# Message columns of an edge network moved from GpSimd's gathers to one-column copies by ScalarE and VectorE

## The chip, the cores and the metric

The kernel runs on one core of one Trainium2 chip. The metric is the device time of one execution in microseconds (us). The median of three runs of the kernel before is 7898.7 us (7895.71 to 7898.76).

## The reference, cut to what matters

Two layers of message passing over 12500 nodes with 96 features and 400000 edges (sorted by destination), each with 32 edge attributes:

```python
def _egnn_conv(x, src, dst, edge_attr, W_msg, W_edge, W_root, b):
    msg = x[src] @ W_msg + edge_attr @ W_edge
    agg = jax.ops.segment_max(msg, dst, num_segments=x.shape[0])
    agg = jnp.where(jnp.isneginf(agg), 0.0, agg)
    return agg + x @ W_root + b
...
c1 = leaky_relu(_egnn_conv(relu(layernorm(x)), ...first weights))
c2 = leaky_relu(_egnn_conv(c1, ...second weights))
return x + c2
```

All data are float32; `src` and `dst` are int32.

## The kernel before

**Node passes.** A first pass normalizes `x`, keeps the transposed features of all nodes in SBUF as `feat_t` (96 partitions and 12500 columns, one column per node, 50000 bytes on each partition), and writes the product `x @ W_msg` as a table of rows, `msg_table[0]`, to HBM. A middle pass gathers the segment ends of the first layer, makes the new `feat_t` and `msg_table[1]`; a last pass makes the output. The span less the busy and idle time of the edge gathers, 7903.6 - 5686.0 - 1855.4 = 362 us, lies in these passes and between them.

**Edge passes.** There are two, one for each layer. Edge `p * 3125 + e` belongs to partition `p`; a pass walks through 125 chunks of T = 25 columns (a column is 128 edges, one for each partition). Buffers form a ring of three chunks, and the loop body holds three chunks, `c` = 0, 1, 2; chunk `k = 3 i + c`. In each chunk:

- SP (`ids_loads`, `attr_loads`, `edge_store`) loads the source numbers `ids`, the numbers of one column once more onto one partition (`picks`), and the attributes, and stores the result `run` of an earlier chunk.
- GpSimd (POOL, `gather_edges`, L386) issues one indirect DMA for each of the first TG = 24 columns: 128 rows of `msg_table` into `rows`. It waits for `ids_loaded`, and for the slot of `rows` to be free (`msg_ready` of the chunk three earlier).
- The 25th column is not gathered as message rows. ScalarE (`pick`, L705) loads 32 node numbers at a time from `picks` into registers and copies, for each, the column `feat_t[:, node]` into `pick_t`; the 128 columns then go through a matmul with `W_msg`. It does 64 of them ahead of, and 64 behind, the copies of `pen` (L721, 25 penalties for each partition) and of the transposed attributes `attr_t` (L724, L726, L727).
- TensorE (`edge_pass`) transposes the attributes (L520), counts the edges per node with one-hot matmuls (`histogram`, first layer only, L507), and then adds for seven groups ("quads") of up to 4 columns the attribute product (L540), the gathered rows times the identity (L543) and, for the last column, the pick product (L548) in a PSUM bank. It waits for all gathers of the chunk ahead of the first group.
- VectorE makes the one-hot tiles (first layer only, L935 and L938) and then walks through the 25 columns with one running maximum each (L958), which waits for the group's `msg_ready`.

The picks as they are in the kernel before:

```python
for at in range(first, last, BATCH):
    act.load(ids_of, picks[0:1, c, at:at + BATCH])
    for n in range(BATCH):
        node = act.snap(ids_of[n], min_val=0, max_val=N - 1)
        ins = act.copy(pick_t[:, c, at + n:at + n + 1], feat_t[0:D, bass.ds(node, 1)])
```

Of the kernel before, what the change touches and what calls it, by code (L numbers as in the profile page):

```python
# [20 lines left out]

# [6 lines left out]
F32 = mybir.dt.float32  # L28
BF16 = mybir.dt.bfloat16
I32 = mybir.dt.int32  # L30
ACT = mybir.ActivationFunctionType
# [14 lines left out]
GT = 5  # L46
# [16 lines left out]
PICKED = 1  # L63
TG = T - PICKED
BATCH = 32
# [18 lines left out]

def freed_columns(g):
# [7 lines left out]
assert P * EPP == E and CHUNKS * T == EPP and LEFT > 0 and len(BANK_OF) == NQ and T % 4 == 1 and P % BATCH == 0  # L93

def build(nc, x, src, dst, edge_attr, w_msg, w_edge, w_root, bias, out):
    with ExitStack() as ctx:  # L97
# [12 lines left out]

        msg_table = [nc.dram_tensor(f"msg_table{l}", (N, D), F32).ap() for l in range(2)]
# [9 lines left out]
        src_columns = src.rearrange("(p k t) -> k t p", p=P, t=T)  # L121
# [4 lines left out]

        ident = sb("ident", [P, P])
# [19 lines left out]
        x_in = rows[0:NP, :, :].rearrange("p c n -> p (c n)")[:, 0:NR * GT * D].rearrange("p (b n) -> p b n", b=NR)  # L147
        node_in = sb("node_in", [P, NR, GT * D])
        msg_out = sb("msg_out", [NP, NR, GT * D])

        feat_t = sb("feat_t", [D + 1, N])
        feat_by_tile = feat_t[:, :].rearrange("d (p n) -> d n p", n=NODES)
        picks = sb("picks", [1, RING, PICKED * P], I32)
        pick_t = sb("pick_t", [D, RING, PICKED * P])
# [42 lines left out]
        ones_made = sem("ones_made")  # L197
        hot_made, hist_done, hist_added = sem("hot_made"), sem("hist_done"), sem("hist_added")
# [17 lines left out]
        class EdgePhase:  # L216

            def __init__(s, name):
                s.attr_loaded, s.ids_loaded = sems(name + "_attr_loaded", RING), sems(name + "_ids_loaded", RING)
                s.picks_loaded, s.picked = sems(name + "_picks_loaded", RING), sem(name + "_picked")  # L220
# [17 lines left out]

        def gathered_by(ph, last, c, t):

            return ph.last_gathered[t // 4] if last and c == LAST else ph.gathered[c]
# [10 lines left out]
        edges = [EdgePhase("edge0"), EdgePhase("edge1")]  # L253
# [5 lines left out]
        def _(sp):  # L259
# [16 lines left out]
            def ids_loads(ph, i, c):  # L276

                k = RING * i + c
                wait_slot(sp, ph.gathered[c], 16 * TG * i)
# [3 lines left out]
                with nc.allow_non_contiguous_dma(reason="one column of src on one partition"):  # L283
                    sp.dma_start(picks[:, c, :].rearrange("o (a p) -> o a p", p=P),
                                 src_columns[bass.ds(k, 1), TG:T, :]).then_inc(ph.picks_loaded[c], 16)
# [59 lines left out]
        def _(pool):  # L345
# [28 lines left out]
            def gather_edges(ph, table, tables_stored):  # L374
# [4 lines left out]
                def step(i, slots=RING, last=False):  # L379
                    for c in range(slots):  # L380
# [4 lines left out]
                        for t in range(TG):  # L385
# [40 lines left out]

            gather_edges(edges[0], msg_table[0], norm.stored)
# [8 lines left out]
        def _(pe):  # L436
# [74 lines left out]
            def edge_pass(ph, layer):  # L511
                def step(i, slots=RING, last=False):
                    for c in range(slots):
                        k = RING * i + c

                        pe.wait_ge(ph.attr_loaded[c], 16 * (i + 1))
                        wait_slot(pe, ph.copied, 3 * k)
                        for g, (t, n) in enumerate(QUADS):
                            into = turn_a if g < 4 else turn_b
                            tr = pe.transpose(into[0:n * DE, (g % 4) * P:(g % 4 + 1) * P],  # L520
                                              attr[:, c, t * DE:(t + n) * DE], ident[:, :])
                            if g in (3, NQ - 1):
                                tr.then_inc(ph.turned, 1)
# [4 lines left out]
                        one_by_one = last and c == LAST  # L528
                        if not one_by_one:
                            pe.wait_ge(ph.gathered[c], 16 * TG * (i + 1))  # L530
# [500 lines left out]
```

## Time and profile before

| | before |
|---|---|
| device time, median of 3 runs | 7898.7 us |
| device time of the profiled execution | 7905.36 us |
| span of the profiled execution | 7903.6 us |
| POOL busy | 5913.8 us (75%) |
| ACT busy | 3685.2 us (47%) |
| PE busy | 3542.4 us (45%) |
| DVE busy | 2892.3 us (37%) |
| DMA, mean share of the 16 engines / rate | 0.34 / 95 GB/s |

### The profile page before, as it was taken

What the parts mean: (1) busy time and instruction counts of PE and PEld (TensorE: products, weight loads), DVE (VectorE), ACT (ScalarE), POOL (GpSimd) and SP (SyncE); (2) the same over time, 40 slices, a digit from 0 to 9 for tenths busy, and PEclk for the clock granted to TensorE, in tenths of its full rate; (3) what the DMA queues carried; (4) which work ended last, traced back from release to release, by engine and by line L of the source; (5) the groups of instructions that cost most, each with busy time, mean ns of one, the idle gap of its engine ahead of it and who ended that gap; (6) DMA issues with size and microseconds to landing.
All of it is one profiled execution on the core that took longest, in us unless ns stands there. A gap on an engine that the chain in (4) does not pass through costs nothing. (4 is left out here: it accounts for less than half of the span.)

```text
span 7903.6 us, 123956 instructions
## 1 busy us (share of the span) xinstructions
PE 3542.4 (45%) x12882; PEld 2268.6 (29%) x12882; DVE 2892.3 (37%) x7095; ACT 3685.2 (47%) x33142; POOL 5913.8 (75%) x6254
## 2 busy tenths in 40 slices
PE   5454444544445444444644344343433434343343
PEld 4333333333333333333532222222222222222223
DVE  5544444444444444444322222222222222222222
ACT  4444444444444444444344444444444444444441
POOL 6777777777777777777777777777777777777776
PEclk9666666666666666666666666666666666666665
DMA  3333333333333333333323333333333333333333
GB/s 106 96 99 92 97 93 97 96 94 98 93 97 92 97 99 93 97 92 97 85 81 97 92 98 92 96 92 97 99 92 96 92 97 96 93 98 92 96 90 103
DMA packets 359316, 750.36 MB, mean 95 GB/s; under 512 B 182440, under 2 KB 195196, under 8 KB 326716
## 3 DMA queue, kind: packets, MB, share of 16 engines
q0 software_dynamic: 198528, 305.34, 17.6%
q1 hardware_dynamic: 150448, 422.60, 15.3%
q10 hardware_dynamic: 9612, 16.35, 0.7%
q14 instruction: 714, 5.85, 0.2%
q8 instruction: 14, 0.23, 0.0%
HBM read 422.02 MB, written 321.80 MB: 94 GB/s over the span
## 5 line engine op out<-in xcount | busy, mean ns | idle before, releaser
L386 POOL DMA_INDIRECT rows<-msg_table,ids x6000 | 5686.0, 948 | 1855.4 <-issue 1842.0
L705 ACT COPY pick_t<-feat_t 96x1 f32 x32000 | 3310.9, 191 | 2171.5 <-issue 2171.5
L958 DVE SCALAR_TENSOR_TENSOR run<-run,pen,bank 128x96 f32<-128x96 f32 x6250 | 1968.2, 315 | 4737.7 <-PE bank L543 4383.5
L540 PE MATMUL bank<-w_blocks,attr_t 128*128 128x384 f32 (+1 forms) x3500 | 1691.8, 571 | 3305.0 <-DMA rows<-msg_table,ids 3223.3
L540 PEld LDWEIGHTS bank<-w_blocks,attr_t 128*128 128x128 f32 (+1 forms) x3500 | 768.9, 234 | 3950.3 <-issue 3522.6
L543 PE MATMUL bank<-rows,ident 128*128 128x384 f32 x3000 | 1457.9, 573 | 0.0
L724 ACT COPY attr_t<-turn_a 128x512 f32<-128x512 f32 x250 | 146.5, 586 | 1724.6 <-PE turn_a L520 1724.6
L543 PEld LDWEIGHTS bank<-rows,ident 128*128 128x128 f32 x3000 | 695.7, 232 | 556.6 <-issue 286.2
L507 PE MATMUL spare_bank<-hot 128*125 128x100 bf16 x3125 | 362.8, 308 | 885.2 <-DVE hot L938 885.2
L507 PEld LDWEIGHTS spare_bank<-hot 128*125 128x125 bf16 x3125 | 342.6, 228 | 921.1 <-DVE hot L938 920.7
L935 DVE TENSOR_TENSOR hot<-iota_bank,node_p 128x3125 bf16<-128x3125 f32 x125 | 426.6, 3413 | 10.4 <-issue 10.3
L938 DVE TENSOR_TENSOR hot<-iota_bank,node_j 128x2500 bf16<-128x2500 f32 x125 | 344.0, 2752 | 0.0
L418 POOL DMA_INDIRECT node_in<-run_rows,end_ids x200 | 193.5, 968 | 65.9 <-issue 54.3
L520 PE MATMUL turn_a<-ident,attr 128*128 128x128 f32 x1000 | 151.6, 273 | 1.1 <-ACT msg_out L648 0.7
L473 PE MATMUL bank<-w_root,feat_t 97*125 97x96 f32 x400 | 100.3, 436 | 78.4 <-DVE node_in L837 78.4
L520 PE MATMUL turn_b<-ident,attr 128*128 128x128 f32 x750 | 123.4, 274 | 0.0
L520 PEld LDWEIGHTS turn_a<-ident,attr 128*128 128x128 f32 x1000 | 118.8, 148 | 1.6 <-ACT msg_out L648 0.9
L473 PEld LDWEIGHTS bank<-w_root,feat_t 97*125 97x125 f32 x400 | 95.2, 325 | 82.8 <-DVE node_in L837 82.7
L548 PE MATMUL bank<-w_msg,pick_t 96*128 96x96 f32 x500 | 115.4, 312 | 0.0
L462 PE MATMUL bank<-w_msg,feat_t 96*125 96x96 f32 x400 | 98.8, 433 | 1.4 <-ACT feat_t L638 1.4
L837 DVE TENSOR_TENSOR node_in<-node_in,bank 125x480 f32<-125x480 f32 x40 | 26.2, 654 | 199.1 <-DMA node_in<-run_rows,end_ids 199.1
L462 PEld LDWEIGHTS bank<-w_msg,feat_t 96*125 96x125 f32 x400 | 95.6, 326 | 2.6 <-issue 2.1
(96 smaller groups left out, 751.2 us busy)
## 6 DMA issues: line engine op xcount, KB each, us to landing
run_rows<-run SPq DMA_DIRECT2D x248, 1200.0 KB, 4.5
attr<-in_edge_attr SPq DMA_DIRECT2D x250, 400.0 KB, 3.3
rows<-msg_table,ids POOLq DMA_INDIRECT x6000, 2.5
msg_table<-msg_out ACTq DMA_DIRECT2D x40, 234.4 KB
out<-msg_out ACTq DMA_DIRECT2D x20, 234.4 KB
rows<-in_x SPq DMA_DIRECT2D x20, 210.0 KB
msg_out<-in_x SPq DMA_DIRECT2D x20, 210.0 KB
ids<-in_src SPq DMA_DIRECT2D x250, 12.5 KB, 1.7
```

Source lines behind the costliest of these rows:

```text
L386: pool.indirect_dma_start(out=rows[:, c, t * D:(t + 1) * D], out_offset=None, in_=table, in_offset=bass.IndirectOffsetOnAxis(ap=ids[:, c, ...
L418: pool.indirect_dma_start(out=node_in[:, b, j * D:(j + 1) * D], out_offset=None, in_=run_rows, in_offset=bass.IndirectOffsetOnAxis(ap=end_ ...
L462: mm = pe.matmul(bank[b % 2][0:NP, j * D:(j + 1) * D], feat_by_tile[0:D, GT * q + j, :], w_msgs[layer][:, :], start=True, stop=True)
L473: mm = pe.matmul(to[0:NP, j * D:(j + 1) * D], feat_by_tile[:, GT * q + j, :], w_roots[layer][:, :], start=True, stop=True)
L507: mm = pe.matmul(spare_bank[0:NP, 0:NODES], hot_p[:, t, :], hot_j[:, t, :], start=(t == 0), stop=(t == T - 1))
L520: tr = pe.transpose(into[0:n * DE, (g % 4) * P:(g % 4 + 1) * P], attr[:, c, t * DE:(t + n) * DE], ident[:, :])
L540: pe.matmul(to, attr_t[0:n * DE, c, g * P:(g + 1) * P], w_blocks[layer][0:n * DE, 0:n * D], start=True, stop=False)
L543: mm = pe.matmul(to[:, 0:rest * D], ident[:, :], rows[:, c, t * D:(t + rest) * D], start=False, stop=True)
L705: ins = act.copy(pick_t[:, c, at + n:at + n + 1], feat_t[0:D, bass.ds(node, 1)])
L935: dve.tensor_tensor(hot_p, iota_bank[:, 0:NP].unsqueeze(1).to_broadcast([P, T, NP]), node_p[:, bass.ds(T * k, T)].unsqueeze(2).to_broadcas ...
L938: dve.tensor_tensor(hot_j, iota_bank[:, 0:NODES].unsqueeze(1).to_broadcast([P, T, NODES]), node_j[:, bass.ds(T * k, T)].unsqueeze(2).to_br ...
L958: dve.scalar_tensor_tensor(out=run[:, c, t * D:(t + 1) * D], in0=was, scalar=pen[:, c, t:t + 1], in1=bank[BANK_OF[g]][:, s * D:(s + 1) * D ...
```

## The change

Of the 25 columns of a chunk GpSimd gathers fewer, as a table by layer and by position in the ring says; the others are picked out of `feat_t`. Columns 21 to 24 make two "words" of two columns each: word 0 (columns 21 and 22) belongs to VectorE, word 1 (23 and 24) to ScalarE. With 22 gathered columns VectorE has column 22 and ScalarE 23 and 24; with 23 gathered columns ScalarE has 23 and 24 and VectorE none.

The byte addresses in SBUF of all columns that may be picked are worked out once (VectorE, in `prepare_edges`), as 16-bit numbers, two side by side in a 32-bit word, and stored in HBM as `pick_words`; SP loads 2 x 128 words for each chunk. A copying engine loads words into registers and shifts the two addresses apart. The register work of the next group of copies is written ahead of the copies of the present group. For that `feat_t` is moved to the low end of SBUF, and the part of SBUF that is set aside for the descriptors of GpSimd's DMAs is cut to 8192 bytes for each partition.

ScalarE does all of its picks in one piece behind `pen`, and the copies of the attributes one chunk ahead (`attr_out(k + 1)`); TensorE transposes the attributes of chunk k + 1 ahead of the matmuls of chunk k. VectorE picks between the one-hot tiles and the first running maximum.

```diff
-PICKED = 1
-TG = T - PICKED
-BATCH = 32
+POOL_COLUMNS = [[22, 22, 23], [22, 22, 22]]
+WORDS = 2
+FROM = T - 2 * WORDS
+DVE_WORD, ACT_WORD = range(WORDS)
+SCRATCH = 8192
...
+def halves(tg, word):
+    return [h for h in range(2) if FROM + 2 * word + h >= tg]
...
+        def pick(engine, copy, c, word, which, size):
+            def loaded(at):
+                words = [engine.alloc_register(f"word{next(serial)}") for _ in range(size)]
+                engine.load(words, picks_by_word[0:1, c, word, at:at + size])
+                return words
+            def unpacked(words, at):
+                columns = []
+                for n, w in enumerate(words):
+                    for h in which:
+                        address = engine.alloc_register(f"address{next(serial)}")
+                        if h == 0:
+                            engine.reg_alu(address, w, 16, ALU.logical_shift_left)
+                        engine.reg_alu(address, w if h else address, 16, ALU.logical_shift_right)
+                        column = engine.snap(address, donate=True, min_val=feat_at, max_val=feat_at + 4 * (N - 1),
+                                             guaranteed_mod_val=0, out_of_modulus=4)
+                        columns.append(((2 * word + h) * P + at + n, column))
+                return columns
+            group = 2 if len(which) == 2 else 6
+            ahead = 2 if size < 16 else 1
+            batches = [loaded(b * size) for b in range(ahead)]
+            groups = [(b, g) for b in range(P // size) for g in range(0, size, group)]
+            ready = unpacked(batches[0][0:group], 0)
+            for n, (b, g) in enumerate(groups):
+                now, ready = ready, None
+                nb, ng = groups[n + 1] if n + 1 < len(groups) else (P, 0)
+                if nb < len(batches):
+                    ready = unpacked(batches[nb][ng:ng + group], nb * size + ng)
+                for to, column in now:
+                    ins = copy(pick_t[:, c, to:to + 1], feat_bytes[:, bass.ds(column - feat_at, 4)].bitcast(F32))
+                if g + group >= size and (b + 1 + ahead) * size <= P:
+                    batches.append(loaded((b + ahead) * size))
+                if ready is None and nb < P:
+                    ready = unpacked(batches[nb][ng:ng + group], nb * size + ng)
+            return ins
...
@@ SP, ids_loads @@
-                wait_slot(sp, ph.picked, k - RING + 1)
+                if ph.by_act[c]:
+                    wait_slot(sp, ph.picked_by_act, turns(ph.by_act, i - 1, c))
+                if ph.by_dve[c]:
+                    wait_slot(sp, ph.picked_by_dve, turns(ph.by_dve, i - 1, c))
+                    sp.dma_start(picks[:, c, :].rearrange("o (w p) -> o w p", w=WORDS),
+                                 pick_words[:, bass.ds(WORDS * k, WORDS)].rearrange("p w -> w p")).then_inc(ph.picks_loaded[c], 16)
@@ SP, ahead of the first ids_loads @@
+            sp.wait_ge(addresses_made, 1)
+            sp.dma_start(pick_words, pick_addresses[:, :].bitcast(I32)).then_inc(words_stored, 16)
+            sp.wait_ge(words_stored, 16)
@@ POOL @@
-                        for t in range(TG):
+                        for t in range(ph.tg[c]):
@@ TensorE, ahead of the histogram of chunk k @@
+                        if not (last and c == LAST):
+                            turn_attr(*((i, c + 1) if c + 1 < RING else (i + 1, 0)))
@@ TensorE, the picked columns of a group @@
+                                if u == max(tg, FROM + 2 * ACT_WORD):
+                                    pe.wait_ge(ph.picked_by_act, turns(ph.by_act, i, c))
+                                if u == tg and ph.by_dve[c]:
+                                    pe.wait_ge(ph.picked_by_dve, turns(ph.by_dve, i, c))
@@ ScalarE, start of the program @@
+            act.dma_start(src_i, src_rows).then_inc(src_loaded, 16)
@@ ScalarE, edge_pass @@
+                            pick(act, act.copy, c, ACT_WORD, halves(ph.tg[c], ACT_WORD), 8).then_inc(ph.picked_by_act, 1)
+                        if not (last and c == LAST):
+                            attr_out(k + 1, (c + 1) % RING)
@@ VectorE, prepare_edges @@
+                dve.tensor_scalar(pick_addresses[:, :].rearrange("p (k t) -> p k t", t=2 * WORDS),
+                                  src_i.rearrange("p (k t) -> p k t", t=T)[:, :, FROM:T], 4.0, float(feat_at),
+                                  ALU.mult, ALU.add).then_inc(addresses_made, 1)
@@ VectorE, edge_pass, at t == 0 @@
+                                which = halves(ph.tg[c], DVE_WORD)
+                                pick(dve, dve.tensor_copy, c, DVE_WORD, which, 32 // len(which)).then_inc(ph.picked_by_dve, 1)
```

## Rows read from the trace of the kernel before

**Rows 1.** The costliest groups, from the page: busy, mean of one | idle before, releaser.

```profile
L386 POOL DMA_INDIRECT rows<-msg_table,ids x6000 | 5686.0, 948 | 1855.4 <-issue 1842.0
L705 ACT COPY pick_t<-feat_t 96x1 f32 x32000 | 3310.9, 191 | 2171.5 <-issue 2171.5
L958 DVE SCALAR_TENSOR_TENSOR run<-run,pen,bank 128x96 f32<-128x96 f32 x6250 | 1968.2, 315 | 4737.7 <-PE bank L543 4383.5
```

**Rows 2.** Who waited for whom, whole span: total us, times, longest.

```profile
PE bank L540 <- DMA rows<-msg_table,ids: 3223.3, 248, 34.5
ACT attr_t L724 <- PE turn_a L520: 1724.6, 249, 12.5
```

**Rows 3.** Timeline of POOL, second layer: start, length, instruction, idle before it.

```profile
4510.55 0.94 POOL L386 DMA_INDIRECT rows<-msg_table,ids  x1 [0.30 <-issue]
4511.80 0.95 POOL L386 DMA_INDIRECT rows<-msg_table,ids  x1 [0.30 <-issue]
```

**Rows 4.** Timeline of ACT, second layer, across the loop's jump.

```profile
4525.57 3.27 ACT L705 COPY pick_t<-feat_t 96x1 f32 x32 [1.42 <-issue]
4530.75 0.98 ACT L705 COPY pick_t<-feat_t 96x1 f32 x9 [1.91 <-issue]
4531.92 2.37 ACT L705 COPY pick_t<-feat_t 96x1 f32 x23 [0.19 <-issue]
4538.97 3.27 ACT L705 COPY pick_t<-feat_t 96x1 f32 x32 [4.67 <-issue]
```

**Rows 5.** Timeline of ACT at the start of the second layer.

```profile
4008.33 0.21 ACT L721 COPY pen<-penalty 128x25 f32<-128x25 f32 x1
4008.44 0.57 ACT L724 COPY attr_t<-turn_a 128x512 f32<-128x512 f32 x1
...
4009.18 0.25 ACT L727 COPY attr_t<-turn_b 32x128 f32<-32x128 f32 x1
4010.41 0.89 ACT L705 COPY pick_t<-feat_t 96x1 f32 x8 [0.98 <-issue]
```

**Rows 6.** Timeline of DVE, one chunk of the first layer.

```profile
2048.09 8.73 DVE L958 SCALAR_TENSOR_TENSOR run<-run,pen,bank 128x96 f32<-128x96 f32 x25 [13.90 <-PE bank L543]
...
2056.91 3.41 DVE L935 TENSOR_TENSOR hot<-iota_bank,node_p 128x3125 bf16<-128x3125 f32 x1
2060.23 2.75 DVE L938 TENSOR_TENSOR hot<-iota_bank,node_j 128x2500 bf16<-128x2500 f32 x1
```

**Rows 7.** Timeline of DVE and POOL from 91 to 111 us.

```profile
91.12 4.22 POOL L386 DMA_INDIRECT rows<-msg_table,ids  x1 [0.30 <-issue]
93.38 1.84 DVE L888 TENSOR_SCALAR run<-run,edge_f 128x3125 f32<-128x3125 f32 x1
...
109.19 0.15 DVE L901 CAST seam<-part_i 128x1 f32<-128x1 int32 x1
109.26 0.15 DVE L903 TENSOR_TENSOR seam<-edge_f 128x1 f32<-128x1 f32 x1
...
110.28 0.95 POOL L386 DMA_INDIRECT rows<-msg_table,ids  x1 [0.30 <-issue]
110.80 0.15 DVE L915 CAST seam_ids<-seam 128x1 int32<-128x1 f32 x1
```

**Rows 8.** Starts and ends of the two edge passes: timeline, and chain that ended last.

```profile
80.96 1.18 POOL L386 DMA_INDIRECT rows<-msg_table,ids  x1 [13.20 <-issue]
...
113.57 0.59 ACT L724 COPY attr_t<-turn_a 128x512 f32<-128x512 f32 x1 [1.87 <-PE turn_a L520]
...
3852.67 0.95 POOL L401 DMA_INDIRECT seam_rows<-run_rows,seam_ids  x1 [8.34 <-issue]
...
3999.68 1.20 ACT L705 COPY pick_t<-feat_t 96x1 f32 x11 [4.27 <-issue]
...
7759.53 3.60 DMA seam_rows<-run_rows,seam_ids
```

More of the change, by code:

```diff
@@ L82, in wait_slot, with turns @@
         engine.wait_ge(semaphore, count)
+def halves(tg, word):
+    return [h for h in range(2) if FROM + 2 * word + h >= tg]
+def turns(columns, i, c):
+    each = [int(n > 0) for n in columns]
+    return sum(each) * i + sum(each[:c + 1])
 def freed_columns(g):
@@ L695, in fin_pass @@
                     step(it)
-            ids_of = [act.alloc_register(f"pick{n}") for n in range(BATCH)]
-            def pick(ph, c, first, last):
-                for at in range(first, last, BATCH):
-                    act.load(ids_of, picks[0:1, c, at:at + BATCH])
-                    for n in range(BATCH):
-                        node = act.snap(ids_of[n], min_val=0, max_val=N - 1)
-                        ins = act.copy(pick_t[:, c, at + n:at + n + 1], feat_t[0:D, bass.ds(node, 1)])
-                return ins
@@ L708, in edge_pass, with attr_out, step @@
-            def edge_pass(ph, turned, setup=None):
-                def step(i, slots=RING):
+            def edge_pass(ph, turned, setup=None):
+                def attr_out(k, c):
+                    wait_slot(act, ph.msg_ready, NQ * (k - RING + 1))
+                    act.wait_ge(ph.turned, 2 * k + 1)
+                    act.copy(attr_t[:, c, 0:4 * P], turn_a[:, 0:4 * P]).then_inc(ph.copied, 1)
+                    act.wait_ge(ph.turned, 2 * k + 2)
+                    act.copy(attr_t[:, c, 4 * P:(NQ - 1) * P], turn_b[:, 0:(NQ - 5) * P]).then_inc(ph.copied, 1)
+                    act.copy(attr_t[0:DE, c, (NQ - 1) * P:NQ * P], turn_b[0:DE, (NQ - 5) * P:(NQ - 4) * P]
+                             ).then_inc(ph.copied, 1)
+                def step(i, slots=RING, last=False):
@@ L710, in step @@
                     for c in range(slots):
                         k = RING * i + c
-                        wait_slot(act, ph.msg_ready, NQ * (k - RING + 1))
-                        act.wait_ge(ph.picks_loaded[c], 16 * (i + 1))
-                        apart(act)
-                        pick(ph, c, 0, PICKED * P // 2)
-                        if setup is not None and isinstance(k, int) and k == 0:
-                            setup()
                         wait_slot(act, ph.columns, T * (k - RING + 1))
@@ L731, in edge_pass @@
                 act.wait_ge(turned, NT * NG)
+                if setup is not None:
+                    setup()
+                attr_out(0, 0)
                 step(0)
@@ L734, in edge_pass @@
                     step(i)
-                step(FULL, LEFT)
+                step(FULL, LEFT, last=True)
             norm_pass()
```

92 lines of the change are left out of this document (56 added, 36 removed).

## The prediction

> **What bounds the kernel now.** The page's table of engines comes first: no engine is busy for more than three quarters of the span, so the busy shares alone name no bound. The costliest groups do. POOL's edge gathers and the idle time ahead of them, 5686.0 + 1855.4 = 7541 us, fill 95% of the span, and the idle time is put down to "issue": POOL waits for nobody [rows 1]. POOL's timeline shows the beat, one gather each 1.25 us, 0.95 busy and 0.30 between them [rows 3]; 24 of them make 30.0 us a chunk. The waits say the same from the other side: TensorE waits 3223 us for gathers, and ScalarE 1725 us for TensorE's transposes, which stand behind the same matmuls [rows 2]. VectorE idles 4738 us ahead of its running maxima [rows 1]. So in both edge passes POOL sets the pace, and a column taken off it is worth 1.25 us until another engine needs longer for its chunk.
>
> **What the change takes from POOL.** The first layer gathers 41 x 67 + 44 = 2791 columns (the last, short turn has two chunks of 22), the second 125 x 22 = 2750: 459 fewer than 6000. At 1.25 us that is 574 us. A chunk would cost POOL 27.9 us in the first layer and 27.5 in the second. What matters is who takes longer than that.
>
> **What it adds to ScalarE.** 256 copies a chunk in place of 128. Their rate: 32 copies take 3.27 us, each 0.19, so they start (3.27 - 0.19) / 31 = 0.0994 us apart [rows 1, 4]. Before, each copy had three register instructions ahead of it, now three for each pair. If the sequencer set the rate, it took 0.0994 / 4 = 0.025 us for an instruction, and 2.5 instructions a copy would give 0.062 us; if the engine itself set it, it stays 0.0994. The rows lean to the engine: from `pen`, 25 columns, to the next copy's start there is 0.11 us, about the same step, where a wait and no address arithmetic stands between [rows 5]. I take 0.0994: 256 x 0.0994 = 25.4 us (low end 15.9).
>
> The Trainium skill, "Vector Engine (DVE) Microarchitecture Reference", section 5.2, says that ScalarE's instructions have about 98 ns of fixed cost each after queue overlap, plus 0.83 ns a column; that is 98.8 ns for a one-column copy, and the trace's 99.4 agrees. By that rule the lighter register work buys no speed of the copies, and the sum is the one given here; by the sequencer's reading it would be the second case below.
>
> The rest of ScalarE's chunk:
> - `pen` and the three attribute copies, from 4008.33 to 4009.18 + 0.25: 1.1 us [rows 5].
> - The loads of registers. A batch's first copy starts 2.10 us behind the last one of the batch before (4530.75 less 4525.57 + 3.08) [rows 4]; less one step, a load of 32 registers costs 2.0 us. A load of 8 costs 0.5 if it goes by the register, 2.0 if it goes by the load. Of the 16 loads two stand ahead of the first copy. The present opening shows 0.98 us of idle time with 32 registers loaded [rows 5]; two loads of 8 fetch half as many. I take 0.6, ends 0.4 and 3.0.
> - The other 14 loads stand between copies. Rows 5 show that a load runs beside copies that are queued: there the first pick starts 1.23 us behind the attribute copy ahead of it, where 2.10 is usual. Per batch of 16 copies the engine needs 1.59 us and the sequencer at most 40 x 0.025 + 0.5 = 1.49. I cost them at nothing; without that cover they are 14 x 0.5 = 7 us a chunk.
> - The jump at the loop's end: 4.67 us of idle time where 1.91 is usual, 2.8 for three chunks, 0.9 a chunk [rows 4]. And short pauses inside batches such as the one at 4531.92 (0.19 idle, 0.28 lost), which I put at 0.25 a chunk (ends 0 and 0.6).
>
> Sum: 25.4 + 1.1 + 0.6 + 0.9 + 0.25 = 28.25 us. That is more than POOL's 27.9 and 27.5: **ScalarE becomes the bound, by a little**, in both layers. Its wait for TensorE goes: the transposes now stand a chunk ahead.
>
> **What it adds to VectorE.** A chunk of the first layer costs it 14.9 us, from 2048.09 to 60.23 + 2.75 [rows 6]. Two of three chunks get 128 copies. One-column VectorE instructions start 0.07 us apart [rows 7], which gives 9.0 us; ScalarE's step as the other end gives 12.7. Each of four loads of 32 registers is issued behind the last copy of a batch, nothing covers it: 8.0 us. Picks of 17.0 to 20.7, I take 19, so 14.9 + 2/3 x 19 = 27.6 us a chunk on average, just under ScalarE (26.2 to 28.7). The second layer has no one-hots and is far off. Running maxima that come later free banks and `rows` slots later, but the ring of three evens out one light chunk in three.
>
> **POOL's rate beside VectorE's copies.** Long VectorE instructions do hold POOL up: the gather at 91.12 takes 4.22 us and ends as the 3125-column instruction from 93.38 does. The gather at 110.28, with one-column instructions all along it, takes 0.95 [rows 7]. I cost it at nothing.
>
> "SBUF — State Buffer", section "SBUF: two separate sides", of the Trainium skill says that a one-source VectorE instruction in a two-port mode locks GpSimd out of a shared port, so that descriptors can't be written. The trace agrees for the long ones; whether a one-column copy takes that mode the page does not say, and the gather at 110.28 shows no price.
>
> **The smaller parts.** TensorE gets two or three pick products more a chunk and fewer row columns; it waits 3223 us now. SP's two waits for the picks of three chunks earlier are met before `rows` comes free. The addresses cost VectorE one instruction and SP a store with a wait, both ahead of the first gather, which waits until 80.96 anyway [rows 8]; the early load of `src` shares the queues with the first pass: 3 us for all of it.
>
> **The sum.** First layer: ScalarE's attribute copies start at 113.57, since they need VectorE's setup, so its picks start at about 115; 115 + 125 x 28.25 = 3646, and some 6 us of tail (the 8.34 us from the last gather to the seam less its landing) give 3652 in place of 3852.67: 201 us. POOL alone would be through at 80.96 + 2791 x 1.25 + 8 = 3578 plus some 12 us lost to the setup: not the bound. Second layer: 3999.68 + 1.6 for the attribute copies, which now come first, + 3531 + 6 = 7538 in place of 7759.53: 221 us [rows 8]. The span becomes 7903.6 - 422 + 3 = 7485. The profiled execution took 7905.4 us, 1.8 more than its span and 6.7 more than the median of the runs: 7485 + 1.8 - 6.7 = **7480 us**, 5.3% less.
>
> **The rivals.**
> 1. *POOL stays the bound* (chance 0.24). Then the copies run at the sequencer's faster rate, or the openings and the jump are partly hidden; ScalarE needs 27.5 or less. 7899 - 574 = 7325 us. For it: the low end of the copies. Against: the 0.11 us step and that the copies alone take 25.4.
> 2. *ScalarE at 29.2 to 29.9, or VectorE at 30 to 31 in the first layer* (0.13). A few of the loads in the stream show, or VectorE's loads and copies cost 24 us: 14.9 + 16 = 30.9, 331 us more than forecast, 7810. Still faster.
> 3. *Slower: the loads in ScalarE's stream are not covered* (0.11, with the two next). Fully exposed they give 35.3 us a chunk and 7480 + 250 x 7 = 9230 us. It decides from 29.9 us a chunk, that is, from 0.12 us for each of the 14 loads, a thin margin. The same side is reached if VectorE's one-column copies don't overlap (0.15 us each, 27 us of picks, 33 us a chunk, 8070), or if they hold up POOL after all (0.15 us on each gather gives back 3.3 us a chunk).
> 4. *No change* (0.02): the gathers don't set the pace in a way that the idle "issue" hides, or gains and losses meet.
>
> The forecast itself (ScalarE at 27.9 to 29.2) has 0.50, with its own range of 7390 to 7720. The range for 8 in 10 starts at POOL's floor and ends where ScalarE's 29.1 lies: 7320 to 7700. Faster by over 0.2% (about what a measurement of this kernel can tell from no change): 0.50 + 0.24 + 0.13 = 0.87; same 0.02; slower 0.11.
>
> **What the profile after would show.** POOL's gathers still 0.95 us and 1.25 apart, but with idle time released by ScalarE's or TensorE's work once in each chunk, 0.4 to 0.8 us on average; ScalarE's copies 0.099 apart, almost no waits on TensorE, busy time near 250 x 256 x 0.1 of copies; idle gaps of about 0.6 us at a pick's start and none in the stream. Copies at 0.06 apart and no idle time on POOL mean rival 1. Gaps of 0.5 us each 16 copies mean rival 3. VectorE without idle time in the first layer, and that layer longer than the second by more than 40 us, means that its picks were sized too small. Gathers longer than 0.95 us in the stretches of VectorE's picks mean that the port counts after all.

## The result: 8.8% slower, and the profile after

The changed kernel takes 8593.6 us (median of four runs, 8589.09 to 8595.15), the kernel before 7898.7 in the runs beside it: a ratio of 1.088 (95% interval 1.0861 to 1.0899). The forecast of 7480 us, and the whole range up to 7700, were wrong, and so was the sign. The profiled execution has a span of 8590.8 us.

The costliest groups after, which answer to [rows 1] (busy, mean ns of one, idle time before them and its releaser), and TensorE's group of picks:

```profile
L305 ACT COPY pick_t<-feat_t 96x1 f32 x64000 | 6339.3, 187 | 1471.1 <-issue 1454.7
L467 POOL DMA_INDIRECT rows<-msg_table,ids x5541 | 5244.0, 946 | 2846.1 <-issue 1655.0
L305 DVE COPY pick_t<-feat_t 96x1 f32 x26752 | 1916.5, 141 | 2270.9 <-issue 2239.6
L1056 DVE SCALAR_TENSOR_TENSOR run<-run,pen,bank 128x96 f32<-128x96 f32 x6250 | 1964.8, 314 | 1122.5 <-PE bank L638 674.6
L638 PE MATMUL bank<-w_msg,pick_t 96*128 96x96 f32 x1418 | 365.7, 360 | 671.0 <-ACT pick_t L305 671.0
```

The gathers are as short as before (946 ns), but POOL now waits 2846 us in all. Beside its own 1655 us of issue, it waits for TensorE's pick products, and those for ScalarE's picks. The waits after (answering to [rows 2]; total, times, longest):

```profile
POOL rows L467 <- issue: 1655.0, 5316, 14.2
ACT pick_t L305 <- issue: 1454.7, 3740, 2.1
POOL rows L467 <- PE bank L638: 1178.0, 224, 8.4
PE bank L638 <- ACT pick_t L305: 671.0, 164, 12.5
```

ScalarE itself waits for almost nobody: of the 1471 us ahead of its copies 1455 are "issue", in 3740 pieces. The page's chain of work that ended last says the same; ACTq is ScalarE's sequencer, L287 the shifts, L278 the load:

```profile
ACT 63%; ACTq 21%; issue 10%; PE 2%; DVE 2%; POOL 2%; DMA 1%; DVEq 0%; POOLq 0%; SPq 0%
ACT pick_t L305 61%; ACTq L287 15%; ACTq L278 5%; POOL node_in L499 2%; ACT attr_t L794 1%; DVE run L1056 1%; PE bank L638 1%; PE bank L544 1%; DVE pick_t L305 0%; DMA node_in<-run_rows,end_ids 0%; ACT attr_t L797 0%; PE bank L628 0%; ACT pen L805 0%; ACT attr_t L796 0%; DVEq L278 0%
```

One chunk of the second layer on ScalarE, which answers to [rows 4, 5]:

```profile
5009.09 0.57 ACT L794 COPY attr_t<-turn_a 128x512 f32<-128x512 f32 x1
5009.56 0.36 ACT L796 COPY attr_t<-turn_b 128x256 f32<-128x256 f32 x1
5009.83 0.25 ACT L797 COPY attr_t<-turn_b 32x128 f32<-32x128 f32 x1
5009.99 0.21 ACT L805 COPY pen<-penalty 128x25 f32 x1
5010.62 1.58 ACT L305 COPY pick_t<-feat_t 96x1 f32 x16 [0.42 <-issue]
5012.43 1.58 ACT L305 COPY pick_t<-feat_t 96x1 f32 x16 [0.23 <-issue]
5015.49 1.58 ACT L305 COPY pick_t<-feat_t 96x1 f32 x16 [1.48 <-issue]
5017.31 1.58 ACT L305 COPY pick_t<-feat_t 96x1 f32 x16 [0.24 <-issue]
5019.13 1.58 ACT L305 COPY pick_t<-feat_t 96x1 f32 x16 [0.24 <-issue]
5020.95 1.74 ACT L305 COPY pick_t<-feat_t 96x1 f32 x16 [0.24 <-issue]
...
5037.90 3.06 ACT L305 COPY pick_t<-feat_t 96x1 f32 x32 [0.24 <-issue]
5040.87 0.57 ACT L794 COPY attr_t<-turn_a 128x512 f32<-128x512 f32 x1
```

(A batch here is the 16 copies that one load of 8 words serves.) The 16 copies of a batch stand (1.58 - 0.19) / 15 = 0.0927 us apart, 1.48 us for 16, but the batches start 1.82 us apart. Behind each there is a gap, and 14 of these 0.34 us make 4.7 us a chunk. Once, ahead of the third batch, the gap is 1.24 us longer. This chunk takes 31.8 us, the next, with the loop's jump in it, 34.7, the one after it 31.7: 32.7 on average, against 30.0 of the gathers before. The passes follow: their last seam gathers start at 4215.6 and 8445.1, where [rows 8] have 3852.67 and 7759.53.

VectorE's picks in the same stretch, which answer to [rows 6]:

```profile
5009.82 1.71 DVE L1056 SCALAR_TENSOR_TENSOR run<-run,pen,bank 128x96 f32<-128x96 f32 x5 [1.35 <-PE bank L638]
5016.69 2.33 DVE L305 COPY pick_t<-feat_t 96x1 f32 x32 [5.16 <-issue]
5021.34 2.33 DVE L305 COPY pick_t<-feat_t 96x1 f32 x32 [2.32 <-issue]
...
5031.02 2.33 DVE L305 COPY pick_t<-feat_t 96x1 f32 x32 [2.32 <-issue]
5033.27 6.95 DVE L1056 SCALAR_TENSOR_TENSOR run<-run,pen,bank 128x96 f32<-128x96 f32 x20
```

Each 32 copies take 4.65 us, and 5.16 us of idle time stand ahead of the first.

### The profile page after: what moved, and what is told of

Read it like the earlier page. It is cut to its first block, busy times and chain, and to the rows that moved or that the text cites. A ratio compares the mean times of both kernels' runs of the same rounds, so it can differ in the third digit from the quotient of the medians.

```text
span 8590.8 us, 177894 instructions
## 1 busy us (share of the span) xinstructions
PE 3950.2 (46%) x13800; PEld 2639.9 (31%) x13800; DVE 4784.8 (56%) x33848; ACT 6677.1 (78%) x65142; POOL 5472.7 (64%) x5795
## 3 DMA queue, kind: packets, MB, share of 16 engines
q14 instruction: 1364, 11.17, 0.4%
## 4 chain that ended last, share of the span: by engine, by line
ACT 63%; ACTq 21%; issue 10%; PE 2%; DVE 2%; POOL 2%; DMA 1%; DVEq 0%; POOLq 0%; SPq 0%
ACT pick_t L305 61%; ACTq L287 15%; ACTq L278 5%; POOL node_in L499 2%; ACT attr_t L794 1%; DVE run L1056 1%; PE bank L638 1%; PE bank L544 1%; DVE pick_t L305 0%; DMA node_in<-run_rows,end_ids 0%; ACT attr_t L797 0%; PE bank L628 0%; ACT pen L805 0%; ACT attr_t L796 0%; DVEq L278 0%
## 5 line engine op out<-in xcount | busy, mean ns | idle before, releaser
L305 ACT COPY pick_t<-feat_t 96x1 f32 x64000 | 6339.3, 187 | 1471.1 <-issue 1454.7
L467 POOL DMA_INDIRECT rows<-msg_table,ids x5541 | 5244.0, 946 | 2846.1 <-issue 1655.0
L305 DVE COPY pick_t<-feat_t 96x1 f32 x26752 | 1916.5, 141 | 2270.9 <-issue 2239.6
L628 PE MATMUL bank<-w_blocks,attr_t 128*128 128x384 f32 (+1 forms) x3500 | 1847.0, 619 | 2859.8 <-DVE run L1056 2776.0
L628 PEld LDWEIGHTS bank<-w_blocks,attr_t 128*128 128x128 f32 (+1 forms) x3500 | 822.3, 257 | 3424.7 <-DVE run L1056 2934.7
L631 PE MATMUL bank<-rows,ident 128*128 128x384 f32 (+2 forms) x3000 | 1423.9, 563 | 0.0
L638 PE MATMUL bank<-w_msg,pick_t 96*128 96x96 f32 x1418 | 365.7, 360 | 671.0 <-ACT pick_t L305 671.0
L638 PEld LDWEIGHTS bank<-w_msg,pick_t 96*128 96x128 f32 x1418 | 292.2, 249 | 744.7 <-ACT pick_t L305 712.7
L601 PE MATMUL turn_a<-ident,attr 128*128 128x128 f32 x1000 | 208.6, 348 | 2.5 <-ACT attr_t L797 1.4
L805 ACT COPY pen<-penalty 128x25 f32 (+1 forms) x250 | 52.2, 209 | 89.5 <-DVE run L1056 89.5
```

The source lines that it names most:

```text
L305: ins = copy(pick_t[:, c, to:to + 1], feat_bytes[:, bass.ds(column - feat_at, 4)].bitcast(F32))
L467: pool.indirect_dma_start(out=rows[:, c, t * D:(t + 1) * D], out_offset=None, in_=table, in_offset=bass.IndirectOffsetOnAxis(ap=ids[:, c, ...
L628: pe.matmul(to, attr_t[0:n * DE, c, g * P:(g + 1) * P], w_blocks[layer][0:n * DE, 0:n * D], start=True, stop=False)
L631: mm = pe.matmul(to[:, 0:rest * D], ident[:, :], rows[:, c, t * D:(t + rest) * D], start=False, stop=(t + n <= tg))
L638: mm = pe.matmul(to[:, (u - t) * D:(u - t + 1) * D], pick_t[:, c, (u - FROM) * P:(u - FROM + 1) * P], w_msgs[layer][:, :], start=False, st ...
```

## The experiments

Each group of runs was made on one chip beside the kernel before, and the ratios are against that. "Theory A" is that ScalarE's chunk is the bound; the rivals are named in the expectations.

**Whose work is it?** First VectorE picks nothing, then ScalarE picks one column in place of two:

```diff
-POOL_COLUMNS = [[22, 22, 23], [22, 22, 22]]
+POOL_COLUMNS = [[23, 23, 23], [23, 23, 23]]   # no_dve
+POOL_COLUMNS = [[24, 24, 24], [24, 24, 24]]   # act_one
```

> VectorE picks nothing and GpSimd gathers 23 columns in every chunk of both layers; ScalarE's work is that of the changed kernel. Theory A (ScalarE alone sets the pace, at 32.7 us a chunk: its register loads are exposed): nothing gained, 8530 to 8610 us, ScalarE's chunk 31.7 with one of three at 34.7. Rival B (VectorE's picks, 21 us a chunk of the second layer, set the pace or hold others up): GpSimd becomes the bound at 28.75 us a chunk, about 7590 us. Rival C (VectorE's copies slow ScalarE's copies or GpSimd's gathers through a shared path): something between.

Measured: 8579.7 us, 1.085 (1.0818 to 1.0881). Without any VectorE pick the loss is nearly all there (as expected): it is ScalarE's.

> The changed scheme with one picked column, by ScalarE, in every chunk, and 24 gathered columns, as in the kernel before. Theory A: ScalarE needs well under 30 us a chunk (16 batches of 8 copies and one load), GpSimd is the bound again at 30.0 us: 7900 to 7920 us, the kernel before to within 0.3%. If something else of the scheme costs time (the words, SP's extra waits, the smaller descriptor space, the order of the transposes), it stays above 7950 us.

Measured: 7915.8 us, 1.001 (0.9998 to 1.0021), as expected. The words, the new order on TensorE and ScalarE, the smaller descriptor store and the one-time addresses cost nothing that can be told; GpSimd is the bound again.

**The loads.** In `few_loads` ScalarE makes only the first two of a pick's 16 loads and uses their words again, in `few_both` VectorE too makes one load in place of four: these two leave part of the loading out, so wrong columns are copied, as many as in the change.

```diff
-                    batches.append(loaded((b + ahead) * size))
+                    batches.append(batches[-1])      # few_both; in few_loads on ScalarE alone
```

> Leaves out 14 of ScalarE's 16 register loads of each chunk; the words of the second load are used again, so wrong columns are copied, in the same number. Theory A: the breaks of 0.33 us behind each 16 copies go, 4.6 us a chunk; ScalarE needs about 27.5 to 28 us, VectorE in the second layer (30.5) sets the pace: 7700 to 7850 us, with copies 0.093 us apart. If the engine's own rate was held back by the sequencer, the copies come closer than 0.093. Rival B: less than 2% gained.

Measured: 7914.4 us, 1.0005 (0.9994 to 1.0017), 64 us above the range but 679 us less than the change. The same copies and the same shifts run through without a gap; the timeline of ScalarE in that run:

```profile
5008.22 0.21 ACT L808 COPY pen<-penalty 128x25 f32 x1
5009.59 23.79 ACT L308 COPY pick_t<-feat_t 96x1 f32 x256 [1.16 <-issue]
5038.80 0.59 ACT L797 COPY attr_t<-turn_a 128x512 f32<-128x512 f32 x1 [5.43 <-PE turn_a L604]
```

256 copies take 23.79 us, 0.0926 apart, the shifts are hidden behind them, and the 1.24 us break of the change is gone as well. ScalarE now waits for TensorE. "The same as before" is two differences that cancel: the first pass ends 112 us earlier (its seam gather starts at 3740.5, before at 3852.67), the second takes 112 us longer (to 7759.1). In the second VectorE is the bound, with a chunk of some 30.5 us from the first pick of one to that of the next:

```profile
5014.73 0.45 DVE L308 COPY pick_t<-feat_t 96x1 f32 x6 [6.56 <-issue]
5045.29 2.33 DVE L308 COPY pick_t<-feat_t 96x1 f32 x32 [4.89 <-issue]
```

The volume of instructions fetched can't be what the change loses by: the queue for instructions moves 11.16 MB here and 11.17 MB in the change (5.85 before).

> Leaves out the register loads behind the first two of ScalarE and behind the first of VectorE in each pick; words are used again, so wrong columns are copied, in the same number. Theory A (the loads are what the change costs, on ScalarE first and on VectorE next): ScalarE needs 23.8 us for 256 copies and about 27.5 us a chunk, VectorE in the second layer about 21 to 23, so GpSimd is the bound again, 27.9 and 27.5 us a chunk: 7330 to 7450 us. If the pace of the run with only ScalarE's loads left out (30.5 us a chunk in the second layer) comes from elsewhere than VectorE's loads, it stays near 7800 to 7900 us.

Measured: 7346.6 us, 0.9308 (0.9289 to 0.9327). With both engines' loads out, the kernel is at GpSimd's pace, which rival 1 had put at 7325. So with the loads in the stream gone the whole loss is gone.

**The size of ScalarE's loads**, 8 words in the change:

```diff
-pick(act, act.copy, c, ACT_WORD, halves(ph.tg[c], ACT_WORD), 8)
+pick(act, act.copy, c, ACT_WORD, halves(ph.tg[c], ACT_WORD), 16)  # load16a2; 4 in load4
-            ahead = 2 if size < 16 else 1
+            ahead = 2 if which == [0, 1] else 1                     # load16a2 alone
```

> ScalarE loads 16 words at a time instead of 8, still two batches ahead. Theory A in the form 'the sequencer is the bound: per batch the load (0.44 us plus 0.049 us a word) plus 5 instructions of 0.025 us a word, and queued copies cover no more than that': 3.2 us for 32 copies where two batches of 8 words take 3.64; ScalarE's chunk falls by 3.5 us to 29.2, VectorE's second layer (30.5) is next: about 7950 us. If a load's price goes by the register, nothing changes: 8590 us. If longer loads outrun the queue, each load shows more than 0.33 us: above 8590 us.

> The changed kernel with ScalarE loading 4 words at a time instead of 8. If a load has a fixed part of some 0.4 us (Theory A's form), twice as many loads show more in all: 28 breaks of 0.25 us or more, 7 us a chunk or more in place of 4.6, above 8900 us. If the price goes by the register and queued copies cover short loads fully, the breaks vanish: about 7900 to 8000 us.

Measured: 16 words 8551.9 us, 1.0815 (1.0783 to 1.0846), a miss by 600 us; 4 words 8972.2, 1.1367 (1.1345 to 1.139), as expected. The timeline with 16 words shows both why it gained so little and what ate the gain:

```profile
5000.03 3.06 ACT L305 COPY pick_t<-feat_t 96x1 f32 x32 [1.03 <-issue]
5005.39 3.07 ACT L305 COPY pick_t<-feat_t 96x1 f32 x32 [2.30 <-issue]
5008.92 3.22 ACT L305 COPY pick_t<-feat_t 96x1 f32 x32 [0.46 <-issue]
...
5016.27 3.06 ACT L305 COPY pick_t<-feat_t 96x1 f32 x32 [0.47 <-issue]
...
5031.54 0.21 ACT L805 COPY pen<-penalty 128x25 f32 x1 [1.00 <-DVE run L1056]
5038.26 1.86 ACT L305 COPY pick_t<-feat_t 96x1 f32 x19 [6.51 <-issue]
```

A batch of 32 copies takes 3.53 us, 1.77 for 16 in place of 1.82. With loads of 4 words, 96 copies in a row take (11.56 - 0.19) / 95 x 16 = 1.91 us for 16 (the line at 5003.00, `L305 COPY pick_t` x96). So a load's price goes mostly by the word: by these three sizes an estimated 0.1 us of it comes once for each load. The break behind the first batches grew from 1.24 to 1.8 us more than usual. Ahead of a pick's first copy stand 1.03 us where the change has 0.42, and in the chunk with the loop's jump 6.51 us where the change has 2.00 (at 5045.32) and then its break.

**Fewer picks, placed otherwise.** Four plans that say for each place in the ring which columns ScalarE and which VectorE picks:

```diff
+mix6:  c0 ScalarE 23, 24                    c1, c2 ScalarE 24, VectorE 23
+mix7:  c0 ScalarE 23, 24   c1 ScalarE 23, 24, VectorE 22   c2 ScalarE 24, VectorE 23
+mix6h, mix7h: as these, with ScalarE 23 and VectorE 24 where each has one of them
```

> GpSimd gathers 23 columns everywhere; of three chunks ScalarE picks two columns in one and one in the two others, in which VectorE picks the other. Theory A: ScalarE's mean is (31.8 + 2 x 20.8) / 3 + 1 = 25.4 us a chunk, VectorE's 26 in the first layer and 24 in the second, so GpSimd stays the bound at 23 x 1.25 = 28.75 us: 250 x 1.25 = 312 us less than the kernel before, 7590 us, with gathers back to back. If an engine's single heavy chunk is not evened out by the ring of three, 7650 to 7800 us.

> Seven picked columns for three chunks: ScalarE two, two and one, VectorE none, one and one; GpSimd gathers 23, 22 and 23. GpSimd's mean is 28.3 us a chunk, ScalarE's (2 x 31.8 + 20.8) / 3 + 1 = 29.1 us: ScalarE is the bound by a little, 7899 - 250 x (30.04 - 29.1) + 35 for its late start in both layers = about 7690 us, slower than the one with six picked columns by 100 us. If ScalarE's chunks cost less when one in three is light: 7480 to 7590 us.

> As mix6, but VectorE picks column 24, the upper half of its word, which takes one shift for a copy instead of two, and ScalarE's single column is 23. VectorE's chunk with picks falls from about 37 us to 31 in the first layer, its mean to (2 x 31.2 + 18) / 3 = 26.8 us; GpSimd at 28.75 us is the bound in both layers, each pass about 3615 us as the second layer of mix6 was: 7590 to 7630 us. If the first layer of mix6 (4042 us) was slow for another reason than VectorE's shifts, it stays above 7900 us.

> As mix7, but VectorE picks only upper halves (22 and 24). The first layer falls from 3804 us to that of the second (3610) or to ScalarE's mean of 29.1 us a chunk plus its late start, 3670: 7610 to 7670 us. GpSimd's 28.3 us a chunk alone would give 7480.

Measured: mix6 8037.5 us, 1.0183 (1.0166 to 1.02), a miss; mix7 7792.9, 0.9872 (0.9855 to 0.9888), 100 off; mix6h 7632.4, 0.9652 (0.9639 to 0.9665), as expected; mix7h 7986.7, 1.0101 (1.0086 to 1.0116), a miss. Which half of a word an engine picks decides between them. In mix6 VectorE has low halves, and the first pass ends at 4126; in mix6h it has high ones, and that pass ends at 3714. In mix7h ScalarE has the low half in one chunk of three, and ScalarE is the bound. The low half takes two shifts, the high half one, and on VectorE 32 copies took 5.91 us with low halves (mix6) and 4.65 with high ones. On ScalarE a batch of 8 single copies took 1.35 us with low halves (mix7h) and 1.11 with high ones (act_one). 8 shifts more cost 0.24 us on ScalarE, 32 more cost 1.26 us on VectorE: 0.030 and 0.039 us each, if the price goes by the shift. So beside a load the shifts are not hidden. I took it that load, shifts and copies add up in the sequencer. For 16 copies with 24 shifts and a load of 8 the sum is 16 x 0.029 + 24 x 0.030 + 0.64 = 1.82 us, from three batches (1.82, 1.11, 1.35) and three unknowns, hence fitted, and not a test of it.

**That sum put to a test.** The low half is taken by one AND with 65535, so that a pair needs two register instructions and not three. Besides the change itself (and8) it was put into mix7 (mix7and) and into a plan in which both layers have the columns of the first (two_layers, with loads of 16 and of 8 words):

```diff
                         if h == 0:
-                            engine.reg_alu(address, w, 16, ALU.logical_shift_left)
-                        engine.reg_alu(address, w if h else address, 16, ALU.logical_shift_right)
+                            engine.reg_alu(address, w, 65535, ALU.bitwise_and)
+                        else:
+                            engine.reg_alu(address, w, 16, ALU.logical_shift_right)
```

> The changed kernel with one edit: the low half of a word is taken by one AND with 65535 in place of two shifts, so that a pair of copies costs ScalarE 2 register instructions and not 3. Theory A in its sequencer form (every instruction 0.030 us on ScalarE's sequencer, a load of 8 words 0.63): a batch of 16 copies takes 32 x 0.030 + 0.63 = 1.59 us in place of 1.82, a chunk of ScalarE 3.7 us less, 29.0 with the loop's jump; VectorE, which needs 30.5 in the second layer and 31 in two of three chunks of the first, is then the bound: 7850 to 8000 us in all. Theory B (the load stalls the engine for a fixed 0.24 us behind 16 copies, whatever the instructions between): batch 1.82 as before, 8590 us.

> The seven-column plan (chunk 0: ScalarE 2; chunk 1: ScalarE 2, VectorE 1; chunk 2: one each; POOL 23, 22, 23) with the AND. By the sequencer's sum ScalarE's batch of 8 single copies costs 24... that is 8 x 2 x 0.030 + 0.63 = 1.11 us for either half, its chunks about 29, 29, 20, mean 26 with the jump, and VectorE's 32 copies 2 x 32 x 0.039 + 2.15 = 4.65 us; both under POOL's 22.67 x 1.25 = 28.3: 7470 to 7560 us. If VectorE's two chunks a turn at about 31 us are not evened out by the ring: 7600 to 7700.

> Both layers as the change's first (POOL 22, 22, 23), the AND, and ScalarE's loads of 16 words two batches ahead. By the sequencer's sum 32 copies cost 64 x 0.030 + 1.13 = 3.05 us, at the engine's own floor of 32 x 0.0926 = 2.96; ScalarE then needs 28.1 us a chunk, POOL 27.9: 7400 to 7560 us. If the long breaks at the load after the first batches, seen when only the loads' size was changed, come back: 7800 to 8000.

> The same plan and AND with loads of 8 words: 1.59 us for 16 copies, ScalarE about 29.1 us a chunk, VectorE about 27 to 28 on average: 7600 to 7700 us. By Theory B (1.82 us stays): 8550.

Measured: and8 9316.7 us, 1.1801 (1.1783 to 1.1819); mix7and 8159.5, 1.0337 (1.0323 to 1.0351); two_layers_and16 9174.6, 1.1619 (1.1603 to 1.1635); two_layers_and8 9315.9, 1.1802 (1.1786 to 1.1818). All four missed, on the slow side of both theories. A batch of 16 copies takes longer, not shorter, in and8:

```profile
5003.66 1.58 ACT L306 COPY pick_t<-feat_t 96x1 f32 x16 [0.40 <-issue]
5005.65 1.84 ACT L306 COPY pick_t<-feat_t 96x1 f32 x16 [0.40 <-issue]
5009.21 0.93 ACT L306 COPY pick_t<-feat_t 96x1 f32 x9 [1.73 <-issue]
```

The order of the built program's instructions on ScalarE tells why. In the change six neighbouring shifts stand in a single instruction (listed as ISA), in and8 each register operation is one of its own:

```
after   L287 ISA
after   L305 COPY pick_t<-feat_t 96x1 x4
and8    L287 REGISTER_ALU
and8    L289 REGISTER_ALU
and8    L287 REGISTER_ALU
and8    L289 REGISTER_ALU
and8    L306 COPY pick_t<-feat_t 96x1 x4
```

**No shifts at all.** Each address has a 32-bit word of its own, three columns of words for a chunk; the plan of columns is that of the change. Loads are made one batch ahead, where the change makes them two ahead.

```diff
-        pick_addresses = sb("pick_addresses", [P, CHUNKS * 2 * WORDS], U16)
+        pick_addresses = sb("pick_addresses", [P, CHUNKS * 3], I32)
...
+            batches = [(u, at) for at in range(0, P, size) for u in columns]
+            for u, at in batches:
+                words = loaded(u, at)
+                for m, w in enumerate(words):   # snap and copy, no shift
```

> One address per 32-bit word, no shifts at all: the three picked columns of a chunk as 3 x 128 whole words, ScalarE's loads 16 words for 16 copies, VectorE's 32 for 32; plan and all else as in the change. By the refitted sequencer's sum (a copy 0.029 us, a fused shift 0.030, a load of n words 0.13 + 0.0625 n) a batch of 16 copies costs 1.13 + 0.47 = 1.60 us in place of 1.82 although it loads twice the words, and VectorE's 32 copies 2.13 + 1.25 = 3.4 in place of 4.65. ScalarE then needs about 28.5 us a chunk, VectorE 25: 7450 to 7650 us. If what counts is the loaded words alone (the sum is wrong and the shifts are free), 2 x 0.5 us more: 9000. If the queue between sequencer and engine holds fewer than 11 copies, the load of 1.13 us isn't covered: 1.8 us and more a batch, 8500.

> As the one with 16 words, with loads of 8 words for 8 copies on ScalarE: by the sum 0.63 + 0.24 = 0.87 us for 8, 1.74 for 16, ScalarE about 31 us a chunk: 8000 to 8200 us.

> As the one with 16 words, with loads of 32 words for 32 copies on ScalarE: by the sum 2.1 + 0.94 = 3.04 us for 32, 1.52 for 16, which is near the engine's own 1.48; it needs 22 copies queued ahead of the engine while the load runs. If so, ScalarE 27 us a chunk and POOL the bound again: 7330 to 7450 us. If fewer can be queued, each load shows by what isn't covered: with 10 queued 1.1 us of 2.1, 4.1 us for 32 copies, 9000 us.

Measured: whole16 7755.4 us, 0.9823 (0.9809 to 0.9836), 100 above its range; whole8 7623.2, 0.9656 (0.9642 to 0.9671), 380 better than expected; whole32 9312.5, 1.1791 (1.1775 to 1.1807), the case named there of a queue too short. The timeline of ScalarE with loads of 8 words, then with 32:

```profile
5004.66 3.06 ACT L292 COPY pick_t<-feat_t 96x1 f32 x32
5008.16 0.84 ACT L292 COPY pick_t<-feat_t 96x1 f32 x8 [0.44 <-issue]
5010.13 0.84 ACT L292 COPY pick_t<-feat_t 96x1 f32 x8 [1.13 <-issue]
5011.32 7.69 ACT L292 COPY pick_t<-feat_t 96x1 f32 x80 [0.35 <-issue]
5019.21 10.74 ACT L292 COPY pick_t<-feat_t 96x1 f32 x112 [0.20 <-issue]
5030.15 1.60 ACT L292 COPY pick_t<-feat_t 96x1 f32 x16 [0.20 <-issue]
```

```profile
5018.97 3.06 ACT L292 COPY pick_t<-feat_t 96x1 f32 x32 [3.40 <-issue]
5022.95 3.06 ACT L292 COPY pick_t<-feat_t 96x1 f32 x32 [0.92 <-issue]
5026.93 3.06 ACT L292 COPY pick_t<-feat_t 96x1 f32 x32 [0.92 <-issue]
```

With loads of 8 words ScalarE has twice as many words to load, in 32 loads for a chunk and not 16, and yet the kernel is 970 us faster than the change: 112 copies run through with their 14 loads among them, 0.095 us apart. So neither the loads (whole8 has more of them) nor the shifts (few_loads has all of them) show alone; both together, as the packed words need them, do. With 32 words at a time each load shows about 1.0 us (3.98 us a batch less 32 x 0.0927) of its some 2.0 [rows 4]. The rest is covered, which is some 11 copies' worth; that more were not queued ahead is how I read it.

The sum has a miss here too. It gives 0.64 + 8 x 0.029 = 0.87 us for 8 copies in whole8, the engine took 8 x 0.095 = 0.76. (The other reading gives 0.63, which 0.76 allows.) What part of a batch's 1.82 us belongs to the load and what part to the fused instructions stays open.

**The best version.** Whole words with a plan that leaves ScalarE one column in one chunk of three:

```diff
+PLAN (ScalarE; VectorE): layer 1: 23 24;  -   | 23 24; 22 | 24; 23
+                         layer 2: 23 24; 22   | 23 24; 22 | 24; 23
```

> Whole words with loads of 8, and another plan of columns: first layer ScalarE 2, 2, 1 and VectorE 0, 1, 1 (POOL 23, 22, 23, 28.3 us a chunk), second layer ScalarE 2, 2, 1 and VectorE 1, 1, 1 (POOL 22, 22, 23, 27.9 us). ScalarE, which with two columns in every chunk needed 28.0 us and the loop's jump, 28.8 on average, comes down to about 25. If POOL is then the bound, the passes become 3550 and 3500 us in place of 3600 and 3607: 7450 to 7550 us. If VectorE's chunks of the second layer (8.7 us of running maxima, 14 of picks and 5 of idle time before them, 28) can't be evened out, the second pass stays at 3600: 7580 to 7640.

Measured: 7457.4 us, 0.9445 (0.9432 to 0.9458), as expected, and the fastest that leaves nothing out. Its groups and waits:

```profile
L454 POOL DMA_INDIRECT rows<-msg_table,ids x5624 | 5318.8, 946 | 1742.6 <-issue 1701.7
```

```profile
PE bank L615 <- DMA rows<-msg_table,ids: 2583.5, 238, 29.9
```

POOL waits for nearly nothing but its own issue, as before the change: the gathers set the pace again, with 376 fewer of them.

## Why the prediction was wrong

**What bounds the kernel before, and POOL's price** held. Taking columns off GpSimd pays as worked out (1.25 us a column) whenever nobody else is slower: few_both came within 22 us of rival 1's 7325, whole8_plan as forecast from 28.3 and 27.9 us a chunk. The step that ScalarE becomes the bound held too, and no_dve shows it; but by some 5 us a chunk (32.7 against GpSimd's 27.9 and 27.5), not "by a little".

**The step that failed is ScalarE's 14 loads in the stream, costed at nothing.** It rested on one comparison: the engine needs 1.59 us for 16 copies, the sequencer at most 40 x 0.025 + 0.5 = 1.49. Measured, the engine needs 1.48, and a batch takes 1.82, which the engine's own pace does not account for. Both sides were off, each against the cover. The copies' step had a floor below what the kernel before showed (0.0927, not 0.0994). So the 0.0994 of [rows 4] was not the engine's floor, and the reading that I had set aside ("if the sequencer set the rate") was probably the better one; no run shows it by itself. The 0.025 us for an instruction had no ground: it divided 0.0994 by four instructions, and the built program has two, a copy and one fused instruction. What a load of 8 words costs the sequencer, put at 0.5, no run shows by itself: 0.64 by one fit, 0.40 by the other. [rows 5] were over-read: that a load runs beside queued copies is true, and whole8 and whole16 show it well, but here the packed words gave it shifts to do between the loads, and 4.7 us a chunk showed.

The terms of ScalarE's chunk, forecast and measured (5009.09 to 5040.87, and the mean of three chunks):

| term | forecast, us | measured, us |
|---|---|---|
| 256 copies | 25.4 | 23.7 |
| `pen` and attributes | 1.1 | 1.1 |
| opening of the pick | 0.6 | 0.4 |
| 14 loads in the stream | 0 | 4.7 |
| break ahead of the third batch | none | 1.2 |
| pauses | 0.25 | 0.6 |
| jump, a third of it | 0.9 | 1.0 |
| sum | 28.25 | 32.7 |

(32.7 - 28.25) x 250 = 1113 us, which is the distance from 7480 to 8593.

**The rivals.** Rival 3 named this mechanism, its place and the point from which it decides: 0.12 us for each load. The price was 0.34, so a third of a microsecond per load, three times the threshold, turned 5% faster into 9% slower. Its "thin margin" was seen and given 0.11, shared with two others. The fully exposed 9230 was too much: a gap is 0.34 us and not 0.5. Rival 1 counted on the low end of the copies, 0.062 us apart; in no run are ScalarE's closer than 0.0926.

**VectorE** was sized for the first layer only, at 19 us for a pick. There the pick takes about 16 us (2023.83 to 2039.9), since its opening is hidden behind the one-hots. The second layer was put down as "far off" without a sum, though VectorE picks in all three of its chunks there. Its pick takes 5.16 + 2.33 + 3 x 4.65 = 21.4 us, with 8.7 of running maxima over 30 us a chunk. The copies were right (0.07 apart); the opening was not (5.16 us of idle time where 2.0 was allowed), nor were the three other loads with their shifts (about 2.4 each). So it is the second bound, behind ScalarE: with ScalarE's loads alone out (few_loads) the kernel is still 434 us above the forecast, and the second pass is slower than before.

**POOL's port** cost nothing, as forecast: 946 ns for a gather with 26752 VectorE copies, 948 before without any [rows 1]. "SBUF — State Buffer", section "SBUF: two separate sides", of the Trainium skill warned of a locked port, and of float32 copies within SBUF by name, which the prediction did not say; in this kernel the one-column copies show no such price. The 98 ns that the Trainium skill gives for a ScalarE instruction ("Vector Engine (DVE) Microarchitecture Reference", section 5.2) is above the 92.7 measured here. That the trace before agreed with it (99.4) was luck, and it had strengthened the reading that failed.

## What to carry to other kernels

When register work and engine work are close, do not call a load into registers hidden on one comparison whose two sides differ by 0.1 us: leave the loads out in a run, and the register work in another, before the design rests on them. Packing two values to a word saved half of the loading, and the kernel took 970 us longer than with one address to a word (whole8), where the shifts fall away. Count the instructions of the built program, not those of the source. Size every layer, also the one that looks far from the bound. Of a margin of 0.1 us in an inner batch that repeats 3500 times, say what each side's error does to the sign, and weigh the chances by that.

## What the runs showed of the hardware that was not expected

- One-column ScalarE copies run at 0.0926 us apart when registers are ready (few_loads), VectorE's at 0.0706 in the change and 0.061 without shifts (whole8).
- A load of registers grew with its words on ScalarE: with the same shifts and copies to each word, 32 copies took 3.64 us with loads of 8 words and 3.53 with 16. In whole32 some 1.0 us of each load of 32 words shows, where [rows 4] have 2.0.
- A batch of 16 copies with 24 shifts in 4 fused instructions took 1.82 us, with 16 single register operations 1.98 (and8). By the fitted sum that is 0.030 us for a fused and 0.054 for a single operation, an estimate that other readings of the same batches match.
- The queue for instructions moved 5.85 MB before, 11.17 in the change and 13.93 in and8. The volume alone did not slow a kernel: few_both moves 11.16 MB and takes 7346.6 us.
- Left open: the break at the first loads in the stream (1.24 us with 8 words, about 2 with whole words of 16, 2.5 with 32, none without loads); the 5.16 us ahead of VectorE's first pick in the second layer; how a batch's time splits between load and fused shifts, and why they don't overlap.
